# A two-layer graph-attention kernel: halves of the first loads, value products by query tile and key parity, and another order of mask and low part

## What was changed

It has three parts. (1) The first loads of queries and keys, each one transfer, become two transfers of half the token tiles (near and far) with semaphores of their own; ScalarE's and GpSimd's first splits wait for the near halves. (2) In the products with values each matmul streams 128 columns (one query tile) where it streamed 256, and the four groups of output partitions hold query tile 0 and 1 for even keys, then for odd keys. `o_part` has 256 columns where it had 512, `finish` transposes two tiles where it had four, and the reduction adds two groups where it added four. (3) In layer 1's loop on VectorE, where the tile `E_LEAD` ahead is turned, its mask comes ahead of the next tile's low part.

```diff
-            o_part = sb0("o_part", [P, 2 * QB])
+            o_part = sb0("o_part", [P, 2 * P])
...
+        k_near, q_near = sem("k_near"), sem("q_near")
...
+        def pair_half(n, h):
+            return raw_pair[n][:, h * (NT // 2):(h + 1) * (NT // 2), :, :].rearrange("p t b d -> p t (b d)")
+        def dram_half(src, h):
+            return src[:, h * (NT // 2):(h + 1) * (NT // 2), 0:2 * HD]
...
-            load_pair(0, xt_dram, q_in[0])
+            sp.dma_start(pair_half(0, 0), dram_half(xt_dram, 0)).then_inc(q_near, 16)
+            sp.dma_start(pair_half(0, 1), dram_half(xt_dram, 1)).then_inc(q_in[0], 16)
...
                 if j == 0:
+                    pool.wait_ge(k_near, 16)
+                elif j == 1:
                     pool.wait_ge(k_in[0], 16)
                 elif j == 2:
-                    pool.wait_ge(q_in[0], 16)
+                    pool.wait_ge(q_near, 16)
...
-                for i in range(2 * QT):
+                for i in range(2):
                     mm = pe.transpose(score_ps[:, slot, i * P:(i + 1) * P], o_part[:, i * P:(i + 1) * P], ident[:])
...
-                for q in range(4):
-                    j = 4 * g + q
-                    mm = pe.matmul(o_ps[HD * q:HD * q + HD, s % 2, :], raw[b][2][:, j, :], pt[:, j, :],
-                                   start=(g == 0 and s % 2 == 0), stop=(g == PVG - 1), skip_group_check=True)
+                for j in range(4 * g, 4 * g + 4):
+                    for i in range(QT):
+                        row = HD * (QT * (j % 2) + i)
+                        mm = pe.matmul(o_ps[row:row + HD, 0, (s % 2) * P:(s % 2 + 1) * P], raw[b][2][:, j, :],
+                                       pt[:, j, i * P:(i + 1) * P], start=(j < 2 and s % 2 == 0), stop=(j >= NT - 2),
+                                       skip_group_check=True)
...
-                nc.scalar.copy(o_part[:], o_ps[:].rearrange("p a b -> p (a b)")).then_inc(o_taken, 1)
+                nc.scalar.copy(o_part[:], o_ps[:, 0, :]).then_inc(o_taken, 1)
...
-                for i, landed in enumerate((k_in[0], q_in[0], k_in[0])):
+                for i, landed in enumerate((k_near, q_near, k_in[0])):
...
-            nc.scalar.dma_start(raw_pair[1][:].rearrange("p t b d -> p t (b d)"), kt_dram[:, :, 0:2 * HD]).then_inc(k_in[0], 16)
+            nc.scalar.dma_start(pair_half(1, 0), dram_half(kt_dram, 0)).then_inc(k_near, 16)
+            nc.scalar.dma_start(pair_half(1, 1), dram_half(kt_dram, 1)).then_inc(k_in[0], 16)
...
-                nc.vector.tensor_reduce(total, score_ps[:, slot, 0:512].rearrange("p (i g d) -> p i d g", g=4, d=HD),
+                nc.vector.tensor_reduce(score_ps[:, slot, 512:512 + 2 * QT * HD].rearrange("p (s a) -> p s a", s=2),
+                                        score_ps[:, slot, 0:2 * P].rearrange("p (s h a) -> p s a h", s=2, h=2),
                                         mybir.AxisListType.X, ALU.add).then_inc(folded, 1)
...
             for n in range(UNITS1 - 1):
                 scale(n + SCALE_LEAD)
-                e_lo(n + 1)
-                e_masked(n + E_LEAD)
+                if n + E_LEAD < UNITS1 and turned_tile(n + E_LEAD):
+                    e_masked(n + E_LEAD)
+                    e_lo(n + 1)
+                else:
+                    e_lo(n + 1)
+                    e_masked(n + E_LEAD)
```

## The program it belongs to

```python
N, D, HEADS = 2048, 256, 8          # adj: (2048, 2048) int32, symmetric, about 0.4% ones, with the diagonal

def layer0(x1, x2, v, adj):         # masked attention, 8 heads of 32
    q, k, vv = (a.reshape(N, 8, 32).transpose(1, 0, 2) for a in (x1 * 32 ** -0.5, x2, v))
    scores = jnp.where(adj > 0, jnp.einsum('hnd,hmd->hnm', q, k), -9e15)
    out = jnp.einsum('hnm,hmd->hnd', softmax(scores), vv)
    return out.transpose(1, 0, 2).reshape(N, 256)

def layer1(h, adj, W):              # masked cosine attention
    Wh = h @ W.T
    norms = jnp.linalg.norm(Wh, axis=1, keepdims=True)
    sim = Wh @ Wh.T / (norms * norms.T + 1e-8)
    return softmax(jnp.where((adj > 0) | eye, sim, -inf), axis=1) @ Wh

x = layernorm(x + layer0(x, x2, v, adj))
x = layernorm(x + layer1(x, adj, W))
```

## The kernel as it stood

| | before |
|---|---|
| median of three runs | 728.1 us (727.84 to 728.12) |
| profiled execution | 727.55 us |
| span of the profile | 725.8 us |
| mean granted TensorE clock | 0.989 |
| PE (matmul) busy | 703.2 us, 97% |
| PEld (weight load) busy | 565.5 us, 78% |
| DVE (VectorE) busy | 604.4 us, 83% |
| ACT (ScalarE) busy | 575.7 us, 79% |
| POOL (GpSimd) busy | 179.1 us, 25% |

### One profiled run, no edit

One profiled execution on the slowest core, in us unless ns is written; L12 is line 12 of the kernel. 1 busy time (PEld: TensorE's weight loads), 2 busy tenths in 40 slices (PEclk: granted clock), 3 DMA queues, 4 the chain that ended last, 5 costly groups with the idle time before them and its releaser, 6 DMA issues. The chain is left out here.

```text
span 725.8 us, 16294 instructions
## 1 busy us (share of the span) xinstructions
PE 703.2 (97%) x6160; PEld 565.5 (78%) x6160; DVE 604.4 (83%) x1080; ACT 575.7 (79%) x904; POOL 179.1 (25%) x204
## 2 busy tenths in 40 slices
PE   6899999999999999999999999999998999999995
PEld 6677777777778777877777777777766899999994
DVE  4897898888889889888888898899949768869775
ACT  4999999989999999999999999999969753625302
POOL 6899961100200110020011011111350222222231
PEclk8999999999999999999999999999999999999997
DMA  9954328600271253027025103666600000000001
GB/s 306 226 179 174 117 94 185 89 16 2 59 204 17 59 154 65 1 64 202 14 59 167 24 1 69 107 144 140 127 1 1 1 2 1 1 30 2 29 2 58
DMA packets 89836, 57.93 MB, mean 80 GB/s; under 512 B 78240, under 2 KB 82592, under 8 KB 87712
## 3 DMA queue, kind: packets, MB, share of 16 engines
q1 hardware_dynamic: 87696, 56.37, 31.3%
q10 hardware_dynamic: 2064, 0.52, 0.4%
HBM read 25.43 MB, written 10.49 MB: 49 GB/s over the span
## 5 line engine op out<-in xcount | busy, mean ns | idle before, releaser
L749 PE MATMUL turn_ps<-ident,prob 128*128 128x128 f32 x2048 | 259.8, 272 | 0.0
L1005 ACT ACTIVATE prob<-prob,neg_max 128x2048 f32<-128x2048 f32 x128 | 259.0, 2028 | 0.2 <-DVE neg_max L1225 0.2
L749 PEld LDWEIGHTS turn_ps<-ident,prob 128*128 128x128 f32 x2048 | 236.1, 141 | 25.8 <-issue 0.4
L1013 ACT COPY pt<-turn_ps 128x512 f32<-128x512 f32 x390 | 210.7, 603 | 37.5 <-PE turn_ps L749 36.8
L1225 DVE CUSTOM_DVE_ANT_0 prob<-score_ps,mask,neg_max 128x1024 f32<-128x1024 f32 x128 | 164.3, 1284 | 34.6 <-PE score_ps L729 20.6
L729 PE MATMUL score_ps<-k_hl,q_hl 128*128 128x512 f32 x512 | 184.8, 442 | 3.6 <-DVE neg_max L1225 3.5
L1225 DVE CUSTOM_DVE_ANT_0 prob<-score_ps,mask 128x1024 f32<-128x1024 f32 x128 | 155.9, 1218 | 7.6 <-PE score_ps L729 7.3
L819 PE MATMUL o_ps<-pt,raw_v 128*32 128x256 f32 x2048 | 125.0, 382 | 0.6 <-DVE pt L1255 0.6
L729 PEld LDWEIGHTS score_ps<-k_hl,q_hl 128*128 128x128 f32 x512 | 77.2, 190 | 36.7 <-DVE neg_max L1225 25.8
L819 PEld LDWEIGHTS o_ps<-pt,raw_v 128*32 128x32 f32 x2048 | 59.2, 109 | 59.1 <-issue 25.0
L1255 DVE COPY pt<-turn_ps 128x512 f32<-128x512 f32 x122 | 79.7, 684 | 10.9 <-PE turn_ps L749 9.6
(11 more groups left out here) (149 smaller groups left out, 590.2 us busy)
## 6 DMA issues: line engine op xcount, KB each, us to landing
adj_in<-in_adj SPq DMA_DIRECT2D x11, 1024.0 KB, 5.1
mask_kept<-mask SPq DMA_DIRECT2D x16, 512.0 KB, 4.7
q_hl<-stage SPq DMA_DIRECT2D x24, 256.0 KB, 3.9
attn<-in_adj SPq DMA_DIRECT2D x5, 1024.0 KB, 7.1
k_hl<-stage SPq DMA_DIRECT2D x12, 256.0 KB, 4.5
k_hl<-stage SPq DMA_DIRECT2D x24, 128.0 KB, 3.7
x_raw<-in_x SPq DMA_DIRECT2D x1, 2048.0 KB, 8.5
raw_q<-in_x SPq DMA_DIRECT2D x6, 256.0 KB, 7.1
```

What stands on the lines that cost most here:

```text
L749: mm = pe.transpose(turn_ps[bank_of(s, u)][:, j * P:(j + 1) * P], prob[:, (s % 2) * QT + i, (g * TG + j) * P:(g * TG + j + 1) * P], ident[:])
L1005: nc.scalar.activation(prob[:, slot, :], prob[:, slot, :], ACT.Exp, bias=neg_max[:, r, 1:2], scale=-1.0, accum_out=row_sum[:, r:r + 1]).th ...
L1013: nc.scalar.copy(pt[:, g * TG:(g + 1) * TG, i * P:(i + 1) * P], turn_ps[bank_of(s, u)][:].rearrange("p (a b) -> p a b", a=TG)).then_inc(ac ...
```

## On the chip

The kernel now needs 0.85% less time.

The kernel after takes 722.04 us (median of four runs, 720.31 to 722.72) against 728.11 us before. The ratio is 0.9915, with a 95% interval of 0.9903 to 0.9927: 6.1 us or 0.85% faster. The forecast was 716 us, with a range of 709 to 731 us.

The account below looks back on a forecast made before the run. The prediction took TensorE, closely followed by VectorE, to bound layer 0, and TensorE to bound layer 1's turned tiles after the change. Terms of -6.5, -6 and -1 us, less 1.5 us, gave 716 us, range 709 to 731 us.

Parts of the forecast that it names:

- Layer 1, forecast -6 us: Layer 1's turned tiles: period 2.16 us falls to about 1.8 us, 0.3 us for about 20 of 24 tiles, -6 us.
- The step on VectorE: Layer 1's turned tiles: the next mask fills VectorE's 0.87 us wait for GpSimd's high part, so VectorE needs some 1.4 us.
- Layer 0, forecast -6.5 us: Layer 0, every second step: fewer transposes and a halved reduction let about 0.2 us reach the end, times 32, -6.5 us.
- The doubled matmuls, forecast as free: Layer 0's products with values: 64 matmuls of 128 columns stay near 1.93 us, starts at some 27 ns, bounded by columns.
- strongest counter-case: Layer 0's products: spacing stays about 50 ns, 1.6 us more in each of 64 steps, about 818 us; any slowdown 0.21.
- side figure of about 740 us: Layer 0's products with values: a spacing of 35 ns for the doubled loads and matmuls would already give about 740 us.
- The first loads, forecast -1 us: At the start, ScalarE's first part comes about 1 us sooner than 7.38 us; the chain behind is serial, -1 us.
- forecast of -12 us with everything: Whole kernel: terms summing to -13.5 us, with 1.5 us taken off, for a predicted 716 us.
- waits that reappear: Whole kernel: 1.5 us taken off the summed gain of 13.5 us, for waits expected to come back.

## Afterwards

### Why the prediction was right in its direction, with twice the gain that was measured

**The main cause.** The 6.1 us come from putting the mask of a turned tile ahead of the low part in layer 1. With that edit alone in the kernel before, it took 721.19 us against 727.58 us, 6.4 us less. The new products with values alone cost 1.8 us, and the halved first loads alone gave 1.6 us; -6.4 + 1.8 - 1.6 = -6.2 us, so the three parts add up to the measured 6.1 us, with no sign that one of them needs another.

**Layer 1, forecast -6 us: the size came out, the place did not, and that was luck.** The loop has 64 tiles, 0 to 63 in the program's order, of which 16 to 19, 32 to 39, 48 to 51 and 56 to 63 are turned. The prediction gave about 20 of these 24 tiles 0.3 us each, from a period of 2.16 us that would fall to 1.8. With the new order in the last 8 tiles alone, the kernel took 722.65 us, so these give 4.9 of 6.4 us, 0.6 us each, and the sixteen before them 1.5 us, 0.09 us each. The step on VectorE was right: before, it stood for GpSimd's high part ahead of 19 of the 24 low parts, 12.0 us in all, and 0.6 us with the new order; the low parts of tiles 34 to 36 then start 1.4 us apart, the 1.4 us that it was said to need. What was wrong is to take this wait for TensorE's wherever a tile is turned. TensorE needs about 1.9 us for such a tile, but four buffers of parts lie between the two, and tiles with scores of their own take TensorE some 2.8 us, in which VectorE gets ahead. In the kernel before, TensorE's products started directly behind their low part (0.15 us) in only two of the sixteen earlier turned tiles, 34 and 35, and in tiles 56 to 61, where the program ends and nothing behind hides the chain.

So the sixteen earlier tiles shortened TensorE's own way to tile 56 by only 0.4 us (136.22 us between its products of tiles 0 and 56 with the order alone, 136.66 with the order in the last 8 alone). The other 1.1 us came as a lead: the low part of tile 56 ended 1.44 us ahead of its products in the first of these kernels and 0.37 us in the second, and that lead was spent in the last tiles. TensorE's last rows before:

```profile
708.41 1.32 PE L954 MATMUL turn_ps<-wn_hl,e_hl 128*128 128x258 f32 x9 [0.49 <-DVE e_hl L1416]
...
710.57 0.59 PE L965 MATMUL turn_ps<-wn_hl,e_hl 128*128 128x258 f32 x3 [0.48 <-DVE e_hl L1416]
...
712.73 0.88 PE L965 MATMUL turn_ps<-wn_hl,e_hl 128*128 128x258 f32 x3 [1.56 <-DVE e_hl L1416]
...
714.89 4.85 PE L965 MATMUL turn_ps<-wn_hl,e_hl 128*128 128x258 f32 x21 [1.27 <-DVE e_hl L1416]
```

and after:

```profile
707.73 1.25 PE L968 MATMUL turn_ps<-wn_hl,e_hl 128*128 128x258 f32 x9
...
709.17 0.88 PE L979 MATMUL turn_ps<-wn_hl,e_hl 128*128 128x258 f32 x6
...
710.51 2.76 PE L979 MATMUL turn_ps<-wn_hl,e_hl 128*128 128x258 f32 x21 [0.46 <-DVE e_hl L1432]
```

Before, TensorE waits 0.5, 0.5, 1.6 and 1.3 us for low parts; after, 0.5 us once. The last low part begins at 709.67 us instead of 714.05 us.

**The clock at the end, not forecast.** The 21 products behind the last low part fell from 4.85 to 2.76 us. The granted clock of the kernel before, in tenths of full speed over 40 slices of the span, falls in the last one; after, that slice has a 9 like the rest:

```profile
PEclk8999999999999999999999999999999999999997
```

Over the 21 products themselves (714.90 to 719.70 us) the granted clock was 0.50 before, the level of 1.2 GHz, and 1.00 after, the level of 2.4 GHz. TensorE had stood 1.56 and 1.27 us before them, with three products between; after, it stood 0.46 us. With transposes put into those waits and nothing else changed, the granted clock was 1.00 over these products, they took 2.79 us and the kernel 726.68 us against 727.53 us. So about 1 us of the gain is the clock's (0.85 us by these medians; the stretch behind the last low part is 1.1 us shorter in the profile of the whole change). The Trainium skill, "TensorE: Matmul & The Clock Gate", section "What's actually happening", says that the throttled state is the default and that activity releases it; these two kernels, with and without the transposes, agree.

**Layer 0, forecast -6.5 us: measured +1.8 us.** This is the step that failed. The prediction found both engines full and let 0.2 us of every halved adding up reach the end, 32 times. Fullness was read from averages; the step's own chain was not followed. In a step with an adding up, the scores behind its two transposes need the bank that the step's last mask empties, and that mask waits for scores issued before the transposes. From those earlier scores to the ones behind the mask it is 2.27 us before (313.31 to 315.58 us) and 2.27 us after (314.44 to 316.71 us). TensorE now comes there sooner and stands 0.28 us for the mask; the reduction starts behind the same mask, and the copy behind the reduction then waits for a transpose that TensorE does after those scores (rows after, of an earlier step with an adding up):

```profile
301.05 0.29 DVE L1288 TENSOR_TENSOR attn<-score_ps,inv_sum 128x128 f32<-128x128 f32 x1
301.65 1.29 DVE L1270 COPY pt<-turn_ps 128x512 f32<-128x512 f32 x2 [0.31 <-PE turn_ps L761]
```

VectorE's time saved (0.27 us, where the prediction had 0.35) goes into the 0.31 us that it waits. A kernel with the products cut in two but the old adding up took 729.82 us, one with the adding up halved as well 729.37 us: the saving is worth at most about 0.45 us by these medians, not 6.5 us. What is left is the cost. The longer product group, 1.95 for 1.93 us, comes through step by step (from step 16 to 60 the exponentials of successive steps start 7.944 us apart in the mean, 7.926 before, which makes about 1 us in 64 steps), and 0.7 us is lost once, where the third head's scores wait for the copies of its keys. Why these copies bind only with the narrow products is not settled: with the new products alone the copies were issued from 135.71 us on, before from 135.20 us on. In the whole change they were issued from 135.11 us on, and the scores stood 0.48 us for them all the same, so a later issue is not the reason.

**The doubled matmuls, forecast as free: right.** The prediction's strongest counter-case was that 64 loads and matmuls would keep the spacing of 50 ns, for 818 us. The 64 matmuls took 1.95 us, so their starts lie (1.95 - 0.27) / 63 = 27 ns apart, where 0.27 us is one matmul's length. Half the columns at half the spacing is what the columns as the bound would give. The Trainium skill, same page, section "LDWEIGHTS (loading the stationary operand)", puts a load at its columns divided by 1.2, in ns, which is an estimate of 27 ns for 32 columns. The trace agrees: 64 loads in 1.69 us, 25 ns apart. Loads and columns thus need nearly the same time here, and these runs do not tell which of the two sets the 27 ns; a finer split was not run. The prediction's side figure of about 740 us for a spacing of 35 ns was a slip: that spacing makes a step's products 2.5 to 2.6 us, 0.5 to 0.7 us more in each of 64 steps, and on top of the forecast this is 750 to 758 us.

**The first loads, forecast -1 us: measured -1.6 us** (ratio 0.9980, 0.9970 to 0.9991). The first split moved from 7.38 to 5.48 us, 1.9 us where about 1 us was forecast, and most of it reached the end. That the chain behind it is serial is shown only in part: in the profile with the halves alone the first exponential came 2.3 us sooner, in that of the whole change, where the far half of the keys landed 0.9 us later, 0.5 us sooner.

Against the forecast of -12 us with everything, the 6 us that are missing are layer 0's: 8.3 us between -6.5 and +1.8, less 1.0 us that layer 1 and the first loads gave beyond their terms, and less the 1.5 us that the prediction took off for waits that reappear.

### What to carry to other kernels

Two engines at 97% and 83% do not make every saved microsecond on them count. Follow the step's loop through its waits, and ask which instruction's end the next engine needs; work saved between two points that the other engine's chain fixes was worth next to nothing here.

Where buffers decouple a slow chain from the bounding engine, shortening the chain pays where the buffers run dry, here most of all at the end of the program, where nothing follows to hide it. There it paid twice, as the waits had also lowered TensorE's clock, and that part could be had alone, by filling the waits.

### What the runs showed of the hardware

GpSimd's high part (one operand in, 512 columns) took 0.62 us where VectorE was not in a low part when it started, and 0.87 us in the tiles where it was: 23 of the 64 with the new order, two with the old one (in one of these, in either order, the low part was that of another tensor). A row's normalisation on VectorE went from 0.41 to 0.70 us where it then started during that high part. The new order, first, and then the old one, where the two started apart:

```profile
701.92 0.87 POOL L675 TENSOR_SCALAR e_hl<-kept 128x512 fp32r<-128x512 f32 x1 [0.95 <-DVE kept L1423]
...
703.45 0.68 DVE L1432 TENSOR_TENSOR e_hl<-kept,e_hl 128x512 fp32r<-128x512 f32 x1
703.74 0.87 POOL L675 TENSOR_SCALAR e_hl<-kept 128x512 fp32r<-128x512 f32 x1 [0.95 <-DVE kept L1423]
```

```profile
704.46 0.41 DVE L1462 TENSOR_SCALAR attn<-attn,mean_var,rstd 128x256 f32<-128x256 f32 x1
704.76 0.62 POOL L663 TENSOR_SCALAR e_hl<-kept 128x512 fp32r<-128x512 f32 x1 [1.54 <-DVE kept L1407]
```

The new order thus pays 0.25 us of GpSimd's time in most turned tiles for running the two side by side. The Trainium skill, "SBUF — State Buffer", section "SBUF: two separate sides", says that a VectorE instruction with two inputs in SBUF and a GpSimd one that reads SBUF exclude each other on a shared pair of ports. The low part has two such inputs, and the trace agrees in that the high part was longer nowhere else in layer 1's loop. It also shows the other side: in the three tiles (15, 31 and 47) where a low part started just behind a high part, the low part took 1.10 us for 0.68. The size fits an exclusion only roughly: the high part became 0.25 us longer where about 0.38 us of the low part were still to run.

The landing of the keys' far half varied by 0.9 us between two executions of the same transfers.
